# First attention of a graph network: the softmax weights read from PSUM when the value rows are multiplied

**Trace summary.** The page is one execution under the profiler, slowest core; times in us unless marked ns, Lnnn a source line. Parts: engine busy times, 40 slices in busy tenths (PEclk is TensorE's granted clock), DMA queues, the critical chain, the costliest instruction groups (busy, mean ns, idle before and its releaser), DMA issues. The chain is left out here.

```text
span 4904.8 us, 75058 instructions
## 1 busy us (share of the span) xinstructions
PE 3681.9 (75%) x20786; PEld 2945.3 (60%) x20786; DVE 2898.4 (59%) x5915; ACT 1657.2 (34%) x3757; POOL 2626.4 (54%) x2597
## 2 busy tenths in 40 slices
PE   7885399779989989226059999279999677777188
PEld 6663376657777777125048888257777456665165
DVE  8788374568887878441068999433333645554653
ACT  5563232023333323002036777133333223333032
POOL 0075776677777777465767777500000277775400
PEclk6586689889999999557579999679999868788579
DMA  5065465599999998325158888420000157776300
GB/s 78 3 221 167 149 193 178 178 287 301 312 306 299 304 296 274 98 64 165 31 155 244 242 250 243 123 66 1 0 0 0 48 171 199 198 200 181 94 14 26
DMA packets 642023, 779.41 MB, mean 159 GB/s; under 512 B 149190, under 2 KB 562362, under 8 KB 638107
## 3 DMA queue, kind: packets, MB, share of 16 engines
q0 software_dynamic: 120624, 316.61, 21.6%
q1 hardware_dynamic: 350852, 284.27, 20.5%
q10 hardware_dynamic: 170374, 176.38, 11.6%
HBM read 509.08 MB, written 272.20 MB: 159 GB/s over the span
## 5 line engine op out<-in xcount | busy, mean ns | idle before, releaser
L2019 POOL DMA_INDIRECT a_far<-kv_table,a_index x416 | 488.7, 1175 | 145.9 <-issue 118.9
L2600 POOL DMA_INDIRECT fl_far<-x_table,fl_index x416 | 450.0, 1082 | 145.6 <-issue 127.5
L2334 POOL DMA_INDIRECT a_far<-src_table,a_index x416 | 449.2, 1080 | 132.2 <-issue 124.1
L1450 POOL DMA_INDIRECT by_dst<-dst_row,place x416 | 412.5, 991 | 191.0 <-issue 100.2
L2637 PE MATMUL ps<-fl_w,fl_hid 128*128 128x256 f32 x1664 | 397.7, 382 | 18.5 <-ACT ps L2709 17.4
L3305 POOL DMA_INDIRECT starts<-p_near,p_at x25 | 24.3, 973 | 709.0 <-DMA starts<-p_zero 693.9
L2053 PE MATMUL ps<-a_w,a_edge_t 128*128 128x256 f32 x1664 | 402.3, 385 | 0.0
L2637 PEld LDWEIGHTS ps<-fl_w,fl_hid 128*128 128x128 f32 x1664 | 308.8, 190 | 64.2 <-issue 25.7
L2189 DVE TENSOR_TENSOR a_far<-ps,a_far 128x1024 f32<-128x1024 f32 x208 | 253.9, 1221 | 158.0 <-PE ps L2053 142.3
L2053 PEld LDWEIGHTS ps<-a_w,a_edge_t 128*128 128x128 f32 x1664 | 307.4, 195 | 34.5
L1078 ACT ACTIVATE f_hid<-ps,f_bn 128x320 f32<-128x320 f32 x320 | 197.5, 617 | 327.9 <-PE ps L1032 327.9
(11 more groups left out here) (535 smaller groups left out, 9302.6 us busy)
## 6 DMA issues: line engine op xcount, KB each, us to landing
partial<-a_out ACTq DMA_DIRECT2D x208, 546.0 KB, 4.9
a_edge<-by_dst SPq DMA_DIRECT2D x104, 516.0 KB, 6.5
partial_f<-fl_out ACTq DMA_DIRECT2D x26, 2056.0 KB
dst_row<-in_edge_attr SPq DMA_DIRECT2D x52, 1024.0 KB, 6.1
xn_sb<-q_table SPq DMA_DIRECT2D x416, 128.0 KB
fl_keys<-key_rows SPq DMA_DIRECT2D x26, 1024.0 KB
a_keys<-local_rows SPq DMA_DIRECT2D x104, 128.0 KB, 6.2
xt<-partial SPq DMA_DIRECT2D x14, 512.0 KB
```

The lines of the kernel that those rows point to most:

```text
L1450: self.nc.gpsimd.indirect_dma_start(out=self.table, out_offset=bass.IndirectOffsetOnAxis(ap=self.place[:, n:n + 1], axis=0), in_=self.row[ ...
L2019: gathered[b % 4].count(nc.gpsimd.indirect_dma_start(out=far[:, b, u, :], out_offset=None, in_=kv_table, in_offset=bass.IndirectOffsetOnAx ...
L2334: gathered[b].count(nc.gpsimd.indirect_dma_start(out=far[:, b, u, :], out_offset=None, in_=src_table, in_offset=bass.IndirectOffsetOnAxis( ...
L2600: gathered[q * 4 + t // 4].count(nc.gpsimd.indirect_dma_start(out=far[:, q, t, :], out_offset=None, in_=table, in_offset=bass.IndirectOffs ...
```

**Timings so far.**

| what | before |
|---|---|
| time, median of 3 | 4943.26 us |
| profiled execution, its own span | 4904.8 us |
| whole span, busy: PE / DVE / ACT / POOL | 75% / 59% / 34% / 54% |
| whole run, POOL gathers of this stage, L2019 | 416, mean 1175 ns |
| whole run, POOL scatters of this stage, L1479 | 208, mean 1167 ns |
| whole run, POOL gathers of the last attention, L2334 | 416, mean 1080 ns |
| whole run, POOL scatters of other stages, L1450 | 412 + 206 us busy, mean 991 ns |
| 1100 to 1950 us, DVE value multiply from SBUF, L2227, 128x1024 | mean 1215 ns |
| 1100 to 1950 us, DVE add with a PSUM operand, L2189, 128x1024 | mean 1221 ns |
| 1100 to 1950 us, DVE compares L2201 and L2197, 128x512 | mean 684 and 490 ns |
| 1100 to 1950 us, DVE copy from PSUM, L2253, 128x128 | mean 283 ns |

**Reference program.**

```python
q = (x @ Wq + bq).reshape(n, H, C)
k = (x @ Wk + bk).reshape(n, H, C)
v = (x @ Wv + bv).reshape(n, H, C)
e = (edge_attr @ We).reshape(-1, H, C)
k_j = k[src] + e
v_j = v[src] + e
q_i = q[dst]
alpha = jnp.sum(q_i * k_j, axis=-1) / jnp.sqrt(jnp.float32(C))
amax = jax.ops.segment_max(alpha, dst, num_segments=n)
ex = jnp.exp(alpha - amax[dst])
denom = jax.ops.segment_sum(ex, dst, num_segments=n)
alpha = ex / denom[dst]
out = jax.ops.segment_sum(v_j * alpha[:, :, None], dst, num_segments=n)
```

**Patch.** A fourth 128-column part of bank 0, `WEIGHTS`, is named. After the weights of a chunk are computed, VectorE copies them from SBUF into it, and the multiply of value rows reads them there. In quarters in which the previous chunk's scores and nodes are transposed (every fourth), the multiply comes after `query` and after the wait on `node_copied`; in the other quarters it keeps its place. The multiply also still waits on `summed`, as before. The chain of VectorE has one more link in each half of the loop's body.

```diff
-        SCORES, NODES, TOPS = (ps[:, 0, k * P:(k + 1) * P] for k in range(3))
+        SCORES, NODES, TOPS, WEIGHTS = (ps[:, 0, k * P:(k + 1) * P] for k in range(4))
...
+                def make_msg(i, b):
+
+                    m, s = i * BODY + b - MSG, (b - MSG) % BODY
+                    if not isinstance(i, int) or m >= 2:
+
+                        dve.wait_ge(summed, m * 2 - 2)
+                    w = WEIGHTS.rearrange("p (t h) -> p t h", h=HEADS)[:, (s % 4) * 4:(s % 4) * 4 + 4, :]
+                    nc.vector.tensor_tensor(heads(msg[:, s % 2, :, 0:D]), heads(far[:, s, :, D:2 * D]), w.unsqueeze(3).broadcast_to([P, 4, HEADS, HD]), ALU.mult).then_inc(msg_ready, 1)
+
                 def quarter(i, b, scores, sums):
-                    m = i * BODY + b - MSG
...
-                    if sums:
-                        if s % 4 == 0:
-                            dve.wait_ge(weighed, i * 2 + (b - MSG) // 4 + 1)
-                        if not isinstance(i, int) or m >= 2:
-
-                            dve.wait_ge(summed, m * 2 - 2)
-                        w = weight[:, s // 4, (s % 4) * 4:(s % 4) * 4 + 4, :]
-                        nc.vector.tensor_tensor(heads(msg[:, s % 2, :, 0:D]), heads(far[:, s, :, D:2 * D]), w.unsqueeze(3).broadcast_to([P, 4, HEADS, HD]), ALU.mult).then_inc(msg_ready, 1)
+                    if sums and s % 4 == 0:
+                        dve.wait_ge(weighed, i * 2 + (b - MSG) // 4 + 1)
+                        ch.link(nc.vector.tensor_copy(WEIGHTS, weight[:, s // 4].rearrange("p t h -> p (t h)")))
+                    if sums and c is None:
+                        make_msg(i, b)
                     if scores:
                         query(i, b, 0)
                     if c is not None:
                         dve.wait_ge(node_copied, c + 1)
-
+                        if sums:
+                            make_msg(i, b)
                         ch.link(nc.vector.tensor_tensor(fresh[:, 1:P], node_t[:, 1:P], node_t[:, 0:P - 1], ALU.not_equal))
...
-                run(dve, MSG, quarter, lambda: ch.loop(BODIES - 2, 2 * (1 + 4 + 2)))
+                run(dve, MSG, quarter, lambda: ch.loop(BODIES - 2, 2 * (1 + 4 + 2 + 1)))
```

**After the run.** Faster: a run takes 1.5% less time than it did.

| | before | after |
|---|---|---|
| time, median of 4 runs each on one chip | 4951.93 us | 4874.48 us (4872.22 to 4885.13) |
| ratio to before, 95% interval | | 0.9853 [0.9825, 0.9881] |
| profiled execution, its own span | 4904.8 us | 4872.2 us |
| the stage: start of the first to start of the last sum copy, L2154 | 943.5 us | 872.8 us |
| GpSimd busy with the stage's 624 issues | 731.4 us | 653.9 us |

The kernel became 1.5% faster; 0.0147 x 4952 is 73 us, and the stage alone is 70.7 us shorter in the profiled executions. Their spans differ by only 32.6 us, because other stages differ between the two: the first sum copy comes 7.5 us later, and the filter stage, whose code is the same, took 607.1 us from the start of its first gather to the start of its last in this execution and 576.5 in the other.

What follows compares the result with a forecast made beforehand. It took GpSimd to pace the first attention, with the DMA engines nearly full. Between 28 us allowed by DMA and 58 to 77 us off GpSimd it took 40 us: 4903 us, range 4865 to 4944 us.

Steps and rivals of the forecast that it cites:

- GpSimd sets the pace: First attention stage, about 1040 to 2000 us: GpSimd idle only 0.30 us between issues, while TensorE, VectorE and ScalarE have longer gaps.
- The issues are held by a two-operand instruction from SBUF: At the multiply of value rows: an issue takes 1.96 us instead of 1.00 while VectorE reads two SBUF operands.
- GpSimd saves 58 to 77 us: First attention stage: taking the multiply's weights out of SBUF removes half to two thirds of the issues' excess time.
- The excess of 115 us: Time all 624 issues of the first attention stage take beyond 1.00 us each; 101 us counted over 547 of them.
- two thirds as forecast: Upper end of the share, half to two thirds, of the issues' excess that the change was given.
- The compares keep theirs: The two compares, also on SBUF operands and together about as long as the multiply, keep their part of the excess.
- The new order is a small cost: On VectorE: 26 copies of some 0.28 us and every fourth multiply's wait lie in its slack, at most 10 us.
- The DMA engines allow no more than 312 GB/s, 28 us: First attention stage: DMA engines nearly full; going from about 303 to 312 GB/s allows about 3% of 950 us.
- the full saving: The 58 to 77 us off GpSimd, before any limit from the DMA engines.
- the cut: Taking 40 us, between the 28 us the DMA engines allow and the full 58 to 77 us off GpSimd.
- The 322 GB/s named for the full gain: The DMA rate that the first attention stage would need for the whole GpSimd gain to be seen.

**Why the prediction was right, and where its reasons were short.**

The measured outcome has one main cause. In the first attention stage GpSimd's indirect DMAs, six in each of 104 rounds, one behind the other, set the pace, and before the change many of them were held while VectorE ran an instruction with two SBUF operands. The change ended the holds at the value multiply: issues of 1.6 us or more between 1100 and 1900 us went from 59 to 0, GpSimd's time in the stage's 624 issues fell by 77.5 us (731.4 to 653.9), its idle time stayed (207.2 and 206.9 us), the stage fell by 70.7 us (943.5 to 872.8), and the kernel by 1.5% (0.9853, interval 0.9825 to 0.9881), about 73 us. With the new order alone the stage fell by 29 us, and with the operand in PSUM as well by the rest.

**GpSimd sets the pace: right.** With one more GpSimd instruction in each round, 90 us of it in all, the stage grew by 70 us. With a seventh of the stage's DMA bytes taken away it did not change (872.8 us). TensorE, busy 96% of the stage in the kernel after, was the rival to rule out; GpSimd has no idle time in either kernel that would be a wait for it.

**The issues are held by a two-operand instruction from SBUF: right.** With the order of the new kernel and the weights read from SBUF in all, half or none of the rounds, the stage took 914.8, 891.8 and 872 us; once the weights lay in PSUM, none of 90 issues begun inside the multiply was held. The Trainium skill ("SBUF — State Buffer", "Who interferes with whom") says that a VectorE instruction with two SBUF inputs contends with a GpSimd instruction that reads SBUF; the trace agrees, 1.96 us against 1.00 us for one issue. The same section infers that such a `tensor_tensor` leaves descriptor generation alone. For these indirect DMAs, whose indices lie in SBUF, the trace shows otherwise.

**GpSimd saves 58 to 77 us: about right, and partly for another reason.** It saved 77.5 us. The excess of 115 us was counted against 1.00 us an issue; issues that nothing holds take 1.02 us in the mean, and what the held ones took above that was 96 us in the whole stage. Of it 65.7 us, two thirds as forecast, lay at the value multiply, and all of that went; another 13.4 us went from the compares, where the forecast had nothing. The excess was about 19 us too large, and the 13.4 us at the compares were missing; the two made up for each other, which is luck. The sum took each hold for an independent event. They were coupled. A held issue ends 0.87 us after the compare that held it, the next begins some 0.31 us later, and VectorE's add between compare and multiply lasts 1.22 us: so the next issue begins just inside the multiply and is held for nearly all of it. In the kernel before 49 of 66 multiplies behind a compare that had held an issue held one for 1.9 us or more, and 3 of 19 of the others.

**"The compares keep theirs": wrong.** What the issues held at the compares took above 1.02 us fell from 30.6 to 17.2 us. With only the second operand of one compare moved to PSUM in three of four rounds, the multiply as it had been, 50 us of the 65.7 at the multiply went, the stage took 866.5 us and the kernel 0.9855 of before.

**The new order is a small cost: wrong in sign.** I put at most 10 us on the copy and the displaced multiply. With those alone and the weights in SBUF the kernel took 0.9940 of before and the stage 29 us less. Swapping the first query with the multiply, nothing else, took 0.9863 [0.9840, 0.9887] and a stage of 871.3 us, where the whole change took 0.9831 [0.9806, 0.9855] and 871.1 us on the same chip. The parts don't add up: once the order has broken this step, few of the long holds are left for the operand to remove (5 issues of 1.6 us or more with the swap alone, against 59).

**The DMA engines allow no more than 312 GB/s, 28 us: wrong, and this is the step that made the forecast too small.** I predicted 4903 us, a gain of 40 us, by cutting the full saving down. Measured was 4874 us. The kernel after moves 331 to 335 GB/s at a share of 1.04 to 1.07. A share of 1.01 was among the rows that I read; it should have told me that 1 is no ceiling of this number, and 312 GB/s was only what had been asked for. With the cut left out, 58 to 77 us would have given 4866 to 4885 us. (The 322 GB/s named for the full gain answer to 58 us; 77 us would need 330 by the same working.) The cut also moved the chances: most, 0.52, went to a change within 1%, and the measured 1.5% fell to the other side, at 0.44. That the time lay within 4865 to 4944 us is owed to the width of the range, whose lower end was the full saving.

**What stays open.** Ten profiled executions with between 638 and 663 us of issues all have stages of 866 to 875 us. In most of them GpSimd's issues, its copies and its 0.30 us gaps fill its queue; with nearly all issues unheld (638.0 us) the stage was 875.3 us, and GpSimd's idle time was 22 us longer, in waits for indices from VectorE. Half of TensorE's edge projection left out brought 8 us of that back, and then VectorE waited 26.7 us for edge rows. Whether those rows came late for their bytes or for the time at which their load was issued was not tried. Nor was it tried why the filter stage, whose code the change does not touch, took 594 to 607 us for its gathers in five profiled executions, both of the kernel after among them, and 572 to 584 us in the nine others, among those the kernel before and the kernel that adds the same change in the last attention; it is 20 to 30 us that a profiled span may carry for other reasons.

**What to carry to other kernels.**

Where GpSimd issues DMAs back to back, look at single issues in the timeline: durations in two or three clusters (here 1.00, 1.4 and 1.96 us), the long ones beside a VectorE instruction with two SBUF operands, point to holds, and a mean hides them. Add up the idle time of the engine that you take for the pace: if it stays the same while its busy time and the stage fall together, that speaks for it, and one more instruction on that engine tests it. Before moving operands, try the order: where the time from one issue to the next matches the distance between two such instructions of the other engine, one hold sets up the next, and here swapping two instructions undid that at no cost. The rate and share that the DMA engines show while something else sets the pace is a demand; take it for a ceiling only after a run with fewer bytes has become faster.

**What the runs showed of the hardware.**

- An indirect DMA issued by GpSimd was held by a `tensor_tensor` of two SBUF operands that had begun before it, and finished 0.86 to 0.93 us after that instruction ended (74 issues at the multiply, 62 at the compare L2201, in the kernel before between 1100 and 1900 us). One that began 0.06 or 0.13 us before it was not held (1.03 and 1.00 us). With one operand in PSUM none of 90 was held, and the instruction is as long (1214 and 1215 ns).
- Two other instructions did the same: a `tensor_scalar` whose scalar also comes from SBUF (L2197, 0.48 us; 27 issues of 1.16 to 1.23 us with the compare behind it partly in PSUM), and a `tensor_tensor_scan` of two SBUF operands (0.42 us; 19 issues of 1.16 to 1.19 us, with multiply and compare both reading PSUM). The reduce, with one SBUF operand, held none of 81.
- The holds fell into step: 1.9 us or more behind a held compare in 49 of 66 cases, until a copy of 0.28 us or a swap shifted the multiply by 0.4 or 0.7 us.
- The DMA share in the profile went to 1.07, at 335 GB/s.
